# Row scaling one step behind its statistics, turns spread over steps, row stores issued by ScalarE, and six shared units in the routing's tail

**Profiler page.** The page is one execution under the profiler, slowest core; times in us unless marked ns, Lnnn a source line. Parts: engine busy times, 40 slices in busy tenths (PEclk is TensorE's granted clock), DMA queues, the critical chain, the costliest instruction groups (busy, mean ns, idle before and its releaser), DMA issues.

```text
span 1684.4 us, 18561 instructions
## 1 busy us (share of the span) xinstructions
PE 1474.3 (88%) x7000; PEld 1037.0 (62%) x7000; DVE 671.4 (40%) x1328; ACT 367.3 (22%) x657; POOL 349.3 (21%) x382
## 2 busy tenths in 40 slices
PE   5849999977999999999879788988799999999990
PEld 4527888866888888888666566666444444444430
DVE  3336665544433232142447666675311111111114
ACT  3323222213431222212323222221111111111010
POOL 1001111111224214234213212121112222222210
PEclk9979999996999999989989888898799999999995
DMA  7956344344322001011104102236469999999958
GB/s 229 363 204 165 94 108 124 82 122 135 95 68 75 7 25 51 0 39 66 38 28 163 69 32 69 82 113 231 169 244 384 400 401 398 395 400 400 396 171 305
DMA packets 121298, 292.17 MB, mean 173 GB/s; under 512 B 19200, under 2 KB 36608, under 8 KB 121216
## 3 DMA queue, kind: packets, MB, share of 16 engines
q1 hardware_dynamic: 100976, 248.83, 41.5%
q0 software_dynamic: 7168, 16.78, 4.1%
q10 hardware_dynamic: 13072, 25.43, 4.0%
HBM read 240.41 MB, written 50.59 MB: 173 GB/s over the span
## 4 chain that ended last, share of the span: by engine, by line
PE 59%; DVE 9%; DMA 4%; POOL 2%; issue 2%; ACT 2%; SPq 0%; DVEq 0%; POOLq 0%; ACTq 0%
PE sc L1399 10%; PE acc L1420 5%; PE acc L1377 5%; PE tb L102 5%; PE tb L103 4%; PE tb L104 4%; PE acc L102 4%; PE acc L103 4%; PE acc L104 4%; PE acc L1373 2%; PE sc L102 2%; PE sc L104 2%; PE sc L103 2%; DMA o_parts<-sums_d 1%; PE tb L1388 1%
## 5 line engine op out<-in xcount | busy, mean ns | idle before, releaser
L1100 POOL TENSOR_TENSOR f_h_lo<-f_h,f_h_hi 128x512 fp32r<-128x512 f32 x64 | 82.6, 1290 | 297.1 <-ACT f_h_hi L1522 297.1
L1829 DVE TENSOR_TENSOR e_h<-e_sg,sc 128x384 f32<-128x384 f32 x32 | 17.7, 554 | 255.3 <-PE sc L1399 255.3
L102 PE MATMUL tb<-f_xt_hi,up_hi 128*128 128x512 f32 x256 | 106.1, 414 | 4.8 <-DVE a_kbd L1772 2.5
L1420 PE MATMUL acc<-e_wd,e_ht 128*64 128x512 f32 x384 | 89.5, 601 | 23.1 <-DVE e_ht L1832 23.1
L103 PE MATMUL tb<-f_xt_hi,up_lo 128*128 128x512 f32 x256 | 104.2, 407 | 0.0
L104 PE MATMUL tb<-f_xt_lo,up_hi 128*128 128x512 f32 x256 | 104.0, 406 | 0.0
L102 PE MATMUL acc<-dn_hi,f_h_hi 128*128 128x512 f32 x256 | 100.0, 391 | 0.0
L104 PE MATMUL acc<-dn_lo,f_h_hi 128*128 128x512 f32 x256 | 99.7, 389 | 0.0
L103 PE MATMUL acc<-dn_hi,f_h_lo 128*128 128x512 f32 x256 | 99.6, 389 | 0.0
L1741 DVE TENSOR_TENSOR f_h<-f_relu 128x512 f32<-128x512 f32 x64 | 44.1, 689 | 130.8 <-ACT f_relu L1518 121.4
L97 POOL TENSOR_TENSOR e_carriers<-ident 1x1 f32<-1x1 f32 x64 | 23.8, 371 | 326.4 <-ACT e_y L1589 321.3
(11 more groups left out here) (243 smaller groups left out, 3361.6 us busy)
## 6 DMA issues: line engine op xcount, KB each, us to landing
e_wg<-in_L_ffn_w_gate SPq DMA_DIRECT2D x64, 768.0 KB, 11.1
e_wu<-in_L_ffn_w_up SPq DMA_DIRECT2D x64, 768.0 KB, 14.3
e_wd<-in_L_ffn_w_down SPq DMA_DIRECT2D x64, 768.0 KB, 14.2
v_hi_d<-f_v2hi ACTq DMA_DIRECT2D x16, 512.0 KB, 4.6
v_lo_d<-f_v2lo ACTq DMA_DIRECT2D x16, 512.0 KB, 6.0
a_v_hi<-v_hi_d SPq DMA_DIRECT2D x16, 512.0 KB, 6.6
a_v_lo<-v_lo_d SPq DMA_DIRECT2D x16, 512.0 KB, 10.0
o_parts<-sums_d SPq DMA_DIRECT2D x16, 512.0 KB, 7.6
```

What stands on the lines that cost most here:

```text
L102: pe.matmul(out, l_hi, r_hi, start=first, stop=False)
L1100: pool.tensor_tensor(h_lo[:, c % 2, :], h_f[:, :], h_hi[:, c % 2, :].bitcast(F32), ALU.subtract)\
L1420: mm = pe.matmul(yb[c, :], ht[:, t, c], wd[(2 * q + j) % NSLOT][:, t, :], start=(t == 0), stop=(t == IT - 1))
```

**Starting point.**

| what | before |
| --- | --- |
| time, median of three | 1687.11 us |
| profiled execution: its time, its span | 1686.39 us, 1684.4 us |
| PE busy, share of the span | 1474.3 us, 88% |
| DVE, ACT, POOL busy | 671.4, 367.3, 349.3 us |
| last feed-forward work and attention steps | to about 1172 us |
| tail of the routing, to the first expert matmul | about 1172 to 1228 us |
| 32 expert pairs | about 1228 to 1630 us |
| last scatters, sums and output | to 1684 us |

**Task.**

```
x = x + L0_xattn(layernorm(x), ctx)
x = x + L0_ffn(layernorm(x))     # relu(x up)^2 down + scale * (x W), then a layernorm with gamma, beta
x = x + L1_xattn(layernorm(x), ctx)
x = x + L1_ffn(layernorm(x)):
    top_vals, top_idx = top_k(xf @ w_router.T, 4);  w_tok = softmax(top_vals)
    for each expert: x_ec = its tokens (64 at most)
        y = (silu(x_ec w_gate) * (x_ec w_up)) w_down,  added to its tokens, times w_tok
    combined += (silu(xf w_sh_gate) * (xf w_sh_up)) w_sh_down
```

**Modification.** Statistics and scaling of a row tile are now one step apart (`r_stats` at a step's end, `r_scale` at the start of the next); the next batch's input rows are scaled in the steps ahead, and its turns (`x`) stand one to a step, ahead of `v`. The softmax weights of the routing (`r_w`) come after `rc`. In the feed-forward the output's statistics, scaling, affine step and final sum each lie in a later column block. ScalarE issues the row stores, at `rx`. The tail's six shared units lie otherwise among its routing, the shared weights are loaded earlier, and in the expert pairs the turn of the next rows (`xg`) moves from behind `e_up` to between `ht` and `ey`.

```diff
-EXPERT_AT = {6: 0, 8: 1, 10: 2, 12: 3}
+EXPERT_AT = {7: 0, 9: 1, 11: 2, 13: 3}
...
+            if b > 0 and c == 0:
+                out += [("y_stats", b - 1, st) for st in range(ST)]
+            if b > 0 and c == 1:
+                out += [("y_scale", b - 1, st) for st in range(ST)]
             if b > 0 and 1 <= c < 1 + ST:
-                out.append(("f_fin", b - 1, c - 1))
+                out.append(("f_aff", b - 1, c - 1))
+            if b > 0 and 2 <= c < 2 + ST:
+                out.append(("f_fin", b - 1, c - 2))
...
     def step(g):
+        n = g - ST - 2
+        if n >= 0 and n % M < ST:
+            out.append(("r_scale", n // M, n % M))
...
             out.append(("soft", *divmod(g + 3, M)))
+        for b in range(1, NB):
+            out += [("x", b, k) for k, lag in enumerate((-1, 0, 1, 2)) if g == (b - 1) * M + lag]
...
-            out += [("a_stats", b, g - first + 5)] if b >= 1 and 0 <= g - first + 5 < ST else []
-            out += [("a_scale", b, st) for st in range(ST)] if b >= 1 and g == first - 1 else []
-            out += [("x", b, k) for k, lag in enumerate((-1, 0, 1, 1)) if b >= 1 and g == first + lag]
+            if b >= 2:
+                out += [("a_stats", b, st) for st, lag in enumerate((-6, -5, -5, -4)) if g == first + lag]
+                out += [("a_scale", b, st) for st, lag in enumerate((-3, -3, -2, -2)) if g == first + lag]
+            elif b == 1:
+                out += [("a_scale", b, st) for st, lag in enumerate((-4, -3, -2, -2)) if g == first + lag]
...
-        for lag, kinds in ((4, ("rt",)), (3, ("r_exp", "rc")), (2, ("rl",)), (1, ("rx",)), (0, ("r_stats", "r_scale"))):
+        for lag, kinds in ((4, ("rt",)), (3, ("r_exp", "rc", "r_w")), (2, ("rl",)), (1, ("rx",)), (0, ("r_stats",))):
...
-    plan += [("res", LAST, M - 1), ("r_stats", LAST, 3), ("r_scale", LAST, 3), ("rx", LAST, 2), ("rl", LAST, 0),
-             ("unit", 0), ("rx", LAST, 3), ("r_exp", LAST, 0), ("rc", LAST, 0), ("rl", LAST, 1), ("unit", 1),
-             ("rt", LAST, 0), ("r_exp", LAST, 1), ("rc", LAST, 1), ("unit", 2), ("rt", LAST, 1), ("slots",)]
-    plan += [("unit", n) for n in range(3, 6)] + [("xg", 0)]
+    plan += [("r_scale", LAST, 2), ("res", LAST, M - 1), ("r_stats", LAST, 3), ("rx", LAST, 2), ("unit", 0),
+             ("r_scale", LAST, 3), ("rx", LAST, 3), ("rl", LAST, 0), ("unit", 1), ("r_exp", LAST, 0), ("rc", LAST, 0),
+             ("r_w", LAST, 0), ("rl", LAST, 1), ("rt", LAST, 0), ("unit", 2), ("r_exp", LAST, 1), ("rc", LAST, 1),
+             ("r_w", LAST, 1), ("unit", 3), ("rt", LAST, 1), ("slots",), ("unit", 4), ("unit", 5), ("xg", 0)]
...
-        plan += [("e_gate", q), ("e_up", q)] + ([("xg", q + 1)] if q + 1 < QS else [])
+        plan += [("e_gate", q), ("e_up", q)]
...
-        plan += [("ht", q), ("ey", q)]
+        plan += [("ht", q)] + ([("xg", q + 1)] if q + 1 < QS else []) + [("ey", q)]
...
-                    sp.dma_start(sums_d[n * P:(n + 1) * P, :], a_xr[:, st, :]).then_inc(a_stored[st], 16)
...
-                elif kind == "r_scale":
-                    n = u[1] * ST + u[2]
-                    sp.wait_ge(rn_done, n + 1)
-                    sp.dma_start(xn_d[n * P:(n + 1) * P, :], rn[:, n % 2, :]).then_inc(xn_stored[n % 2], 16)
...
                 elif kind == "rx":
                     b, st = u[1], u[2]
+                    n = b * ST + st
+                    act.wait_ge(rn_done, n + 1)
+                    act.dma_start(xn_d[n * P:(n + 1) * P, :], rn[:, n % 2, :]).then_inc(xn_stored[n % 2], 16)
+                    act.dma_start(sums_d[n * P:(n + 1) * P, :], a_xr[:, st, :]).then_inc(a_stored[st], 16)
                     act.wait_ge(t_full, full(u))
...
-                            act.wait_ge(rn_done, NT)
-                            for st in range(ST):
-                                act.wait_ge(a_stored[st], NB * 16)
+                            act.wait_ge(a_stored[0], NB * 16)
...
+                    if UNITS[n][1] == 0:
+                        dve.wait_ge(a_stored[i + 1], NB * 16)
```

More of the change, by code:

```diff
@@ L657, in feed_forward @@
             out += [("fx", b + 1, k) for k in range(KT)] + [("dn", b, CT - 2), ("dn", b, CT - 1)]
-            out += [(kind, b, st) for kind in ("f_sum", "y_stats", "y_scale") for st in range(ST)]
+            out += [("f_sum", b, st) for st in range(ST)]
         return out
@@ L678, in step @@
             out += [("q", b, i) for i, lag in enumerate((2, 4, 5, 6)) if g == first + lag]
-            out += [("a_stats", b, g - first + 5)] if b >= 1 and 0 <= g - first + 5 < ST else []
-            out += [("a_scale", b, st) for st in range(ST)] if b >= 1 and g == first - 1 else []
-            out += [("x", b, k) for k, lag in enumerate((-1, 0, 1, 1)) if b >= 1 and g == first + lag]
+            if b >= 2:
[3 more added lines that the diff above has]
+                out += [("a_scale", b, st) for st, lag in enumerate((-4, -3, -2, -2)) if g == first + lag]
         return out
     def ending(g):
[L686 to L689, removed]
+        out = {-1: [("f_sum", LAST, st) for st in range(ST)] + [("y_stats", LAST, 0), ("y_stats", LAST, 1)],
+               0: [("y_stats", LAST, 2), ("y_stats", LAST, 3)],
+               1: [("y_scale", LAST, 0), ("y_scale", LAST, 1)], 2: [("y_scale", LAST, 2), ("y_scale", LAST, 3)]}.get(g, [])
+        return out + [(kind, LAST, g - lag) for kind, lag in (("f_aff", 1), ("f_fin", 2)) if 0 <= g - lag < ST]
     def routing(g):
         out = []
-        for lag, kinds in ((4, ("rt",)), (3, ("r_exp", "rc")), (2, ("rl",)), (1, ("rx",)), (0, ("r_stats", "r_scale"))):
+        for lag, kinds in ((4, ("rt",)), (3, ("r_exp", "rc", "r_w")), (2, ("rl",)), (1, ("rx",)), (0, ("r_stats",))):
             n = g - ST - 1 - lag
@@ L817, in main_block @@
     wg, wu, wd = [], [], []
-    for s, kb in enumerate((64, 16, 82, 100, 126, 34, 162)):
+    for s, kb in enumerate((64, 16, 82, 100, 126, 46, 162)):
         wg.append(at(f"e_wg{s}", kb, [P, KT, EI]))
@@ L821, in main_block @@
         wd.append(at(f"e_wd{s}", kb + 12, [P, IT, D]))
-    swg, swu, swd = at("s_wg", 154, [P, KT, EI]), at("s_wu", 52, [P, KT, EI]), at("s_wd", 58, [P, IT, D])
-    s_h, s_sg = at("s_h", 182, [P, IT, S]), at("s_sg", 188, [P, S])
+    swg, swu, swd = at("s_wg", 154, [P, KT, EI]), at("s_wu", 34, [P, KT, EI]), at("s_wd", 40, [P, IT, D])
+    s_sg, s_h = at("s_sg", 182, [P, S]), at("s_h", 184, [P, IT, S])
     empty, tok_f, gat_f = at("e_empty", 148, [CAP, NE]), at("e_tokf", 148.25, [CAP, NE]), at("e_gatf", 148.5, [CAP, NE])
@@ L1039, in _ @@
                     n = b * ST + st
-                    sp.wait_ge(res_done, n + 1)
-                    sp.dma_start(sums_d[n * P:(n + 1) * P, :], a_xr[:, st, :]).then_inc(a_stored[st], 16)
[L1042 to L1047, removed]
-                elif kind == "r_scale":
-                    n = u[1] * ST + u[2]
-                    sp.wait_ge(rn_done, n + 1)
-                    sp.dma_start(xn_d[n * P:(n + 1) * P, :], rn[:, n % 2, :]).then_inc(xn_stored[n % 2], 16)
+                    if st >= 2 and n + ST - 2 < NT:
+                        sp.wait_ge(a_stored[(n - 2) % ST], ((n - 2) // ST + 1) * 16)
+                        load_a_xr(n + ST - 2)
+                elif kind == "rl" and u[2] == 1 and u[1] + 1 < NB:
+                    for n in (u[1] * ST + 2, u[1] * ST + 3):
+                        sp.wait_ge(a_stored[n % ST], (n // ST + 1) * 16)
+                        load_a_xr(n + ST)
                 elif kind == "s" and u[1:] == (LAST - 1, M - 1):
@@ L1061, in _ @@
                     load_down(1)
+                    sp.dma_start(swu[:, :, :], d["L1_ffn_w_sh_up"].rearrange("(p k) i -> p k i", p=P)).then_inc(sh_ld, 16)
+                    sp.dma_start(swd[:, :, :], d["L1_ffn_w_sh_down"].rearrange("(t p) o -> p t o", p=P))\
+                        .then_inc(sh_ld, 16)
                 elif kind == "s" and u[1:] == (LAST, M - 1):
@@ L1070, in _ @@
                     sp.wait_ge(pv_done, STEPS)
-                    sp.dma_start(swu[:, :, :], d["L1_ffn_w_sh_up"].rearrange("(p k) i -> p k i", p=P)).then_inc(sh_ld, 16)
-                    sp.dma_start(swd[:, :, :], d["L1_ffn_w_sh_down"].rearrange("(t p) o -> p t o", p=P))\
-                        .then_inc(sh_ld, 16)
                     sp.wait_ge(zero_stored, 16)
@@ L1135, in _ @@
                     r_mom.rstd(pool, u[1] * ST + u[2])
-                elif kind == "f_fin":
+                elif kind == "f_aff":
                     affine(u[1], u[2])
@@ L1161, in _ @@
                                        ALU.mult).then_inc(pay_done, 1)
-                elif kind == "r_exp":
+                elif kind == "r_w":
                     n = 2 * u[1] + u[2]
@@ L1365, in shared @@
                     pe.wait_ge(res_done, LAST * ST + 2 + n)
-                    pe.wait_ge(sh_ld, (16, 48, 48)[n])
+                    pe.wait_ge(sh_ld, 48)
                 if n == 0:
@@ L1553, in _ @@
                     b, st = u[1], u[2]
```

(7 more changed lines are left out.)

**Effect.** The kernel now needs 2.7% less time.

The changed kernel takes 1639.55 us, the median of four runs (1636.69 to 1640.46); the kernel before, run beside it, takes 1685.18 us. The ratio is 0.9729, with a 95% interval of 0.9693 to 0.9765. The profiled execution took 1639.59 us, with a span of 1637.6 us against 1684.4 us: 46.8 us less.

A forecast was written before the change was run, and what follows sets the result against it. TensorE was taken to set the pace nearly everywhere, with weight transfers limiting the expert pairs. Gains of 25 (steps) + 14 (tail) + 8 (pairs), or 47 us, gave 1640 us, range 1618 to 1664, 0.93 faster.

The forecast's parts named there:

- The scaled rows of the next batch: Attention steps: TensorE's three waits for four scalings of the next batch's rows, 15.1 us in all, would go.
- The row scaling a step later: 16 routing turns: scaling later removes VectorE's stand for GpSimd's root, about 1.2 us each; 10 us reaches TensorE.
- The clock: Attention steps: a dip of TensorE's clock behind such waits should go too, some 5 us.
- the 5 us that were taken off for ScalarE's issues: Attention steps: up to 5 us deducted from the 30 us gain for 32 store issues now on ScalarE.
- The tail: Routing tail: TensorE's waits for normalised rows (7.4 us) and first shared activation (10.6 us) shrink; 14 of 18 us gained.
- both causes: Tail: stores on the expert weights' queue, 11.68 and 16.52 us, and the first activation needing the last of them.
- The expert pairs: Expert pairs: the next rows' turn fills the 23.1 us hidden-copy waits; transfers limit the gain to 8 us.
- The dense feed-forward: Dense feed-forward: hardly any wait to remove, so 0 to 3 us.
- The rival: Blocked ScalarE delays exponentials and casts over 2 us in 16 steps; weights swallow tail's gain: about 1705 us; slower 0.02.

**Why the prediction held, and where some of its steps did not.**

The forecast was 1640 us and the measured time 1639.55 us. The span of the profiled execution fell by 46.8 us: 21.0 us in the attention steps, 15.7 in the tail of the routing, 11.4 in the expert pairs, less 1.4 at the end. The forecast had 25, 14 and 8 us for the first three. The sum was right because errors cancelled, and that is luck; the terms were these.

**The scaled rows of the next batch: right, but the wait brought less and the clock more.** The prediction let 15.1 us of TensorE's waits go when the four scalings are done steps ahead. Those waits fell to 0.5 us, but TensorE's idle time in the steps fell by only 11.0 us, since its waits for the halves of the probabilities, which VectorE makes, rose from 14.2 to 19.2 us. With the statistics, scalings and turns of these rows alone put back, the attention steps went from 278.3 to 296.1 us and the kernel took 1656.14 us. This is the main cause of the measured gain: 17.8 of 46.8 us, give or take some 3 us between profiles of the same steps. Nearly half of it, 8.3 us, was no wait at all, but products that ran at the better clock.

**The row scaling a step later: the step that failed.** The prediction said that this removes VectorE's stand for GpSimd's root, and took 10 us. It removed nothing: VectorE waited 15.1 us for the root in these steps before and 14.3 us after. The statistics are the last entry of one step and the scaling is now the first of the next; nothing lies between them for VectorE, so its order is the one it had. With the scaling placed behind the softmax of that step, VectorE's wait fell to 1.0 us, TensorE's waits for the halves of the probabilities from 19.2 to 10.8 us, and the kernel took 1617.10 us. The stand was real and dear, and the change did not touch it.

**The clock: the step that was too small.** The prediction gave 5 us to it, in the steps alone. There TensorE's busy time fell by 10.0 us for the same products (granted clock 0.90 before, 0.94 after), and in the tail by 4.5 us (0.79 and 0.96). Before the change a wait of 5.29 us for scaled rows was followed by 5.6 us at a granted clock of 0.50, the level of 1.2 GHz, in which products of 512 columns took 0.63 us; in the next 2 us the clock was 0.99, the level of 2.4 GHz, and they took 0.39. The Trainium skill, on its page "TensorE: Matmul & The Clock Gate", Part 1, tells that the clock is gated by how busy the array has been; the trace agrees. So the steps came to 21.0 us instead of 25: 11.0 instead of 15.1 from the rows, nothing instead of 10 from the row scaling, 10.0 instead of 5 from the clock, and no sign of the 5 us that were taken off for ScalarE's issues.

**The tail: right in size, 15.7 us against 14, and with both causes named, but in part by luck.** The two waits named, for normalised rows and for the first shared activation, fell from 18.0 to 3.7 us. A wait of 3.0 us for GpSimd's routing payload is new, so that TensorE's idle time fell by 11.2 us; the other 4.5 us came from the clock, which the prediction had not counted here. The first cause is the first shared activation, which waited for the last row store: with that wait alone taken out of the kernel before, the tail fell from 56.0 to 45.6 us. The other 5.3 us, down to 40.35, are the queue of the stores, the new order of the tail's units and routing, and the earlier loads of the shared weights; how they share it is not shown. That the queue matters is shown: with the stores alone put back on the weights' queue in the changed kernel, the tail grew to 56.1 us. But there the store on the chain stands behind six loads of expert weights issued at the start of the tail, and before the change it stood ahead of them, so this is not what the change saved. The two causes do not add up either, since either can end last: with the stores back on that queue, the activation's old wait cost nothing more (1662.98 against 1662.46 us). On ScalarE's queue the store on the chain still took 8.35 us, while the weights ran; on the weights' queue it took 11.68 us before the change, and 17.00 us when put back, behind the six loads. The Trainium skill's page "DMA: Bandwidth & Descriptors", section "Queues, rings and completion order", says that an engine for transfers takes turns between the queues it has work for and keeps ring order within one; the order of these three numbers agrees.

**The expert pairs: right in direction, undersized, for a reason that hardly bit.** The prediction let TensorE win 8 of 23.1 us, as the transfers would hold it. It won 11.4 us: the wait for the hidden copy fell by 14.9 us, from 0.72 to 0.26 us a pair, and the weights took back only 2.9 us. With the turn of the next rows alone put back, the pairs took the 413.2 us of before. The transfers are busy 0.98 of the stretch, though, and the median gate load now lands 18.3 us after its issue, against 11.1 us.

**The dense feed-forward** was given 0 to 3 us; all that lies ahead of the attention steps moved by 0.2 us.

**The rival**, ScalarE held up by waits and issues, is not to be seen: VectorE's waits for ScalarE's casts of queries and values in the steps were 43.4 us before and 41.3 after, and moving the issues off ScalarE made no stretch shorter. Added to the forecast, its terms, 2 us in each of 16 steps and the 14 us of the tail, give about 1686 us and not the 1705 that the prediction named.

**What to carry to other kernels.**

Two entries that stand a step apart in a plan may still be neighbours on the engine that runs them: read the order of that engine, and the wait itself in the trace, before counting the wait as gone. Before pricing a wait of TensorE, read the granted clock of its stretch. In the attention steps the clock was below 1.00, and idle time and time lost to the clock went in about equal parts (11.0 and 10.0 us with the change, 9.0 and 10.3 us with the row scaling moved behind the softmax). In the tail 11.2 us of idle time went with 4.5 us of clock, and in the expert pairs 23.1 us of waits, 0.72 us each, left the clock at 1.00 and cost no more than their length. Keep small stores that something waits for off a queue, and out of the list of an engine, that carries bulk loads, and let a reuse of memory wait only for the store that covers it.

**What the runs showed that was not expected.**

With the row scaling moved behind other work, removing 13 us of VectorE's waits brought 19.3 us in the steps, where the granted clock rose to 0.99: the busy time of the same products fell from 248.1 to 237.8 us. A store of 256 KB took 8.35 us on ScalarE's queue while the weights ran, and 17.00 us on the weights' queue when six loads of 768 KB stood ahead of it.
